# A graph network's edge counting: count copies on GpSimd, more source one-hots on ScalarE

### What does this kernel compute?

```python
# layer 0, attention over the edges
e = leaky_relu(s[row] + t[col]); m = segment_max(e, row)
ex = exp(e - m[row]); att = ex / segment_sum(ex, row)[row]
agg = segment_sum(att[:, None] * h[col], row)
out = silu(agg) @ base_w.T + einsum('nip,oip->no', b_splines(agg), spline_w)
x = layernorm(x + out)
# layer 1, plain sum over the edges
agg = segment_sum(x[src], dst)
h = relu((agg + x) @ W1 + b1) @ W2 + b2
x = layernorm(x + batchnorm(h) + x)
```

### What was edited?

Three things change. ScalarE makes every third source one-hot from group 14 on (14, 17, ..., 167: 52 of them, where it was 15, 19, ..., 167: 39), 9 groups ahead instead of 6. For the first nine blocks the 16-bit counts are no longer read from PSUM by ScalarE but copied by GpSimd from `stage_h` in SBUF. The PSUM banks come free after the penalty instead of after the third read, and `stage_h` is written again only when GpSimd's copy of the block before is done.

```diff
-SHARED_FROM, SHARED_EVERY, SHARED_AHEAD = 15, 4, 6
+SHARED_FROM, SHARED_EVERY, SHARED_AHEAD = 14, 3, 9
...
@@ gpsimd
             pool.wait_ge(wa_ready, 2 * FT)
-            pool.memset(crc[:, :, N:], 0).then_inc(padded, 1)
+            pool.memset(crc[:, :, N:], 0)
+
+            for b in range(J - 1):
+                pool.wait_ge(fast.staged, b + 1)
+                pool.tensor_copy(crc[:, :, block_columns(b)], stage_h[:, :, 0:BW * CB]).then_inc(counts_kept, 1)
...
@@ scalar, take_block(b)
                 if b:
                     act.wait_ge(side_ready, side("turn", b - 1, len(ROUNDS) - 1) + 1)
-                else:
-                    act.wait_ge(padded, 1)
+                at_least(act, counts_kept, b)
                 act.activation(by_bank(stage_h[:, :, 0:BW * CB]), counts(b % 2), ACT.Copy).then_inc(fast.staged, 1)
                 penalty(act, by_bank(pen[:, :, block_columns(b)]), counts(b % 2)).then_inc(fast.pen_ready, 1)
-                copy_counts(act, b, b % 2).then_inc(fast.block_taken, 1)
...
@@ scalar, after the counting loop
+            act.wait_ge(counts_kept, J - 1)
             act.wait_ge(flag_ready, 1)
...
@@ tensor, count(k), at the first piece of a block
-                        at_least(pe, fast.block_taken, b - 1)
+                        at_least(pe, fast.pen_ready, b - 1)
...
@@ tensor, twice after the counting loop
-            pe.wait_ge(fast.block_taken, J - 1)
+            pe.wait_ge(fast.pen_ready, J - 1)
```

More of the change, by code:

```diff
@@ L319, in gnn_kernel @@
         flag_ready = sem("flag_ready")
-        padded = sem("padded")
+        counts_kept = sem("counts_kept")
         off_ready = sem("off_ready")
```

### What does the profiler show before the change?

The page is one execution under the profiler, slowest core; times in us unless marked ns, Lnnn a source line. Parts: engine busy times, 40 slices in busy tenths (PEclk is TensorE's granted clock), DMA queues, the critical chain, the costliest instruction groups (busy, mean ns, idle before and its releaser), DMA issues.

```text
span 622.9 us, 7963 instructions
## 1 busy us (share of the span) xinstructions
PE 551.6 (89%) x2819; PEld 463.8 (74%) x2819; DVE 466.5 (75%) x995; ACT 425.1 (68%) x655; POOL 7.1 (1%) x27
## 2 busy tenths in 40 slices
PE   5678675699999689999999999999999989999991
PEld 2446442589999568888778867777888889999991
DVE  6899889787877578898999799999789372203274
ACT  2388999667665987678776879997983274334354
POOL 1000000000000000000000000000000020000000
PEclk9777998699999879999999999999999999999996
DMA  8100000610000700000000220000002100000005
GB/s 236 8 2 1 1 1 2 239 66 2 1 0 1 279 26 0 1 0 1 2 0 2 81 88 1 1 0 2 2 0 68 46 22 1 2 1 2 0 1 164
DMA packets 12372, 21.04 MB, mean 34 GB/s; under 512 B 2492, under 2 KB 5734, under 8 KB 12331
## 3 DMA queue, kind: packets, MB, share of 16 engines
q1 hardware_dynamic: 12331, 20.51, 10.4%
HBM read 17.95 MB, written 2.56 MB: 33 GB/s over the span
## 4 chain that ended last, share of the span: by engine, by line
PE 66%; DVE 24%; ACT 6%; issue 2%; DMA 1%; ACTq 0%; SPq 0%; DVEq 0%
PE ps L1691 11%; PE ps L1693 11%; PE ps L1692 11%; DVE oh_key L1073 5%; PE ps L1726 4%; PE ps L1727 4%; PE ps L1651 3%; PE ps L1653 3%; PE ps L1652 3%; PE ps L1666 3%; PE ps L1739 3%; PE ps L1741 3%; PE ps L1740 3%; DVE oh_src L1066 3%; DVE covered L459 2%
## 5 line engine op out<-in xcount | busy, mean ns | idle before, releaser
L1691 PE MATMUL ps<-wh,bh 128*125 128x512 f32 x360 | 148.0, 411 | 10.0 <-DVE wl L1271 6.3
L1693 PE MATMUL ps<-wh,bl 128*125 128x512 f32 x360 | 143.5, 399 | 0.0
L1692 PE MATMUL ps<-wl,bh 128*125 128x512 f32 x360 | 143.2, 398 | 0.0
L1691 PEld LDWEIGHTS ps<-wh,bh 128*125 128x125 f32 x360 | 67.8, 188 | 27.0 <-DVE wl L1271 8.2
L1693 PEld LDWEIGHTS ps<-wh,bl 128*125 128x125 f32 x360 | 67.7, 188 | 17.3
L1692 PEld LDWEIGHTS ps<-wl,bh 128*125 128x125 f32 x360 | 67.8, 188 | 14.6
L1541 PE MATMUL ps<-oh_key,oh_src 125*128 125x230 f16 (+24 forms) x315 | 54.6, 289 | 23.5 <-ACT oh_src L693 14.7
L838 ACT ACTIVATE wh<-ps 128x512 fp32r<-128x512 f32 x46 | 27.5, 597 | 51.0 <-PE ps L1693 49.6
L1541 PEld LDWEIGHTS ps<-oh_key,oh_src 125*128 125x128 f16 x315 | 27.6, 109 | 42.2 <-DVE oh_key L1073 34.4
L1281 DVE TENSOR_TENSOR bl<-duo,bh 128x1250 fp32r<-128x1250 f32 x36 | 52.2, 1450 | 0.9 <-ACT bh L846 0.9
L1271 DVE TENSOR_TENSOR wl<-ps,wh 128x512 fp32r<-128x512 f32 x46 | 31.4, 683 | 26.4 <-ACT wh L838 26.2
(11 more groups left out here) (187 smaller groups left out, 1132.9 us busy)
## 6 DMA issues: line engine op xcount, KB each, us to landing
raw<-in_L_gnn_spline_w SPq DMA_DIRECT2D x5, 2048.0 KB, 8.5
x_f<-in_x SPq DMA_DIRECT2D x1, 2240.0 KB
base<-in_L_gnn_base_w SPq DMA_DIRECT2D x6, 256.0 KB, 9.2
w_st<-in_L_gnn_W SPq DMA_DIRECT2D x1, 1024.0 KB, 6.1
w1f<-in_L_gnn_W SPq DMA_DIRECT2D x1, 1024.0 KB, 5.2
w2f<-in_L_gnn_W SPq DMA_DIRECT2D x1, 1024.0 KB, 5.3
out<-x_f SPq DMA_DIRECT2D x1, 896.0 KB
out<-x_f SPq DMA_DIRECT2D x1, 672.0 KB
```

Source lines behind the costliest of these rows:

```text
L1691: pe.matmul(o, high, wh[q % 2][:, :], start=start, stop=False)
L1692: pe.matmul(o, high, wl[q % 2][:, :], start=False, stop=False)
L1693: last = pe.matmul(o, low, wh[q % 2][:, :], start=False, stop=stop)
```

### How long did it take before?

| | |
|---|---|
| time before, median of 3 | 624.03 us (623.33 to 624.09) |
| time of the profiled execution | 624.67 us |
| span of the profiled execution | 622.9 us |
| busy: TensorE, VectorE, ScalarE, GpSimd | 551.6, 466.5, 425.1, 7.1 us |
| busy from 26 to 64 us (38 us): TensorE, VectorE, ScalarE | 28.45, 37.58, 34.14 us |
| busy from 67 to 90 us (23 us): TensorE, VectorE, ScalarE | 14.49, 23.00, 21.91 us |
| chain that ended last | TensorE 66%, VectorE 24%, ScalarE 6% |

### What was expected?

The prediction took VectorE to bound the counting stage: 9.1 us lost to GpSimd copies, less 2.2 us of one-hots and 1.5 us of waits, gave +5.4 us, so 629.4 us, 8 times in 10 between 619 and 636.

### What happened to the run time?

New time over old: 1.0058, so slower.

The changed kernel took 627.48 us (median, 625.42 to 627.84), the kernel before beside it 624.06 us: 3.4 us slower, a ratio of 1.0058 with an interval of 1.0044 to 1.0072. The two profiled executions lie only 2.5 us apart: 627.2 against 624.67 us, with spans of 625.4 and 622.9 us. What the traces add up to is to be held against these 2.5 us.

A forecast was written before the change was run, and what follows sets the result against it.

The forecast's parts named there:

- VectorE sets the pace of the counting stage: Counting stage, about 8 to 106 us: VectorE hardly idles except 5.0 us; time it saves or loses lands in full.
- The two engines exclude each other for a copy's length: GpSimd and VectorE at SBUF: each of nine copies, 1.3 us, holds VectorE up; two cost nothing, 9.1 us lost.
- 13 source one-hots off VectorE save 2.2 us: VectorE in the counting stage: 13 source one-hots go to ScalarE, at 0.17 us each in the chain, 2.2 us saved.
- ScalarE's load was called even: ScalarE in the counting stage: gains 10.4 us of one-hots, loses nine count copies of 11.2 us, about even.
- 1.5 of the 5.0 us of waits for the penalty go: VectorE before the largest-value operation: longer lead and PSUM banks free one copy earlier take 1.5 us off the wait.
- The sum: Whole kernel: 9.1 us lost less 2.2 and 1.5 us saved, +5.4 us, so 629.4 us; slower had chance 0.56.
- The other side: GpSimd copies don't hold VectorE up, or only where it waits: about 619.5 us; faster had chance 0.34.

### Why was the prediction right?

The main cause of the slowdown: each GpSimd copy of 125x1260 that falls on a busy VectorE makes one of its operations 1.0 us longer (1.24 to 1.30 us instead of 0.24 or 0.30), while VectorE sets the pace. Seven of the nine copies did so, 7.0 us in all. With the copies moved to DMAs out of two staging buffers (the conversion to integers left out) the same kernel took 622.62 us instead of 627.48, and was 1.2 us faster than the kernel before. With each copy made twice it took 635.95 us.

The 3.4 us can be walked through in measured steps, each against the kernel before: the copies taken off ScalarE at no price to VectorE (DMA copies, old sharing), -3.7 us; the new sharing on top of that, +2.5 us; GpSimd in place of the DMAs, +4.6 us. The last is less than 7.0 us because a VectorE that is held up comes later to the penalty and waits less for it, 3.0 us instead of 5.6.

Step by step:

- **VectorE sets the pace of the counting stage.** The forecast rested on this, and it held: stretching VectorE's operations by 9.2 us more, in the run with doubled copies, moved the time by 8.5 us. Its waits for ScalarE's penalty must be counted in: with the new sharing and the copies left on ScalarE, no operation was stretched, VectorE waited 10.7 us instead of 5.0, and the kernel took 4.9 us more than before.
- **The two engines exclude each other for a copy's length; two of nine copies cost nothing; 7 x 1.3 = 9.1 us lost.** The mechanism and the counts were right: exactly seven one-hots were stretched, and two copies fell into waits for the penalty. That two are free was luck in part: it takes a VectorE that is already waiting for the penalty, and with the old sharing only one copy was free and eight one-hots were stretched. The size was too high: the loss was 1.0 us each, so 7.0 us, for a copy that itself takes 1.24 us when it gets in at once. Why it is 0.2 us less than the copy's length, no run took apart. The Trainium skill, "SBUF — State Buffer", section "Who interferes with whom", says of GpSimd and a VectorE instruction in a two-port mode that whichever issues first gets the pair of ports that they share for the whole instruction, while the other blocks. The traces agree with the exclusion: beside a copy of 102.76 to 104.00 us stands a one-hot of 102.80 to 104.05 us. That it is the ports, and in which mode the one-hots ran, no row shows.
- **13 source one-hots off VectorE save 2.2 us.** The kernel made 118 of them on VectorE instead of 131, as forecast, and this part lies on VectorE's path. Its size was not measured alone; with the copies on DMAs, the new sharing let the last key one-hot begin 2.4 us later although VectorE waited 4.1 us more, which leaves 1.7 us for it. But the second half of the sharing was taken as free: ScalarE's load was called even, since 10.4 us came and 11.2 us went. It was VectorE that paid for them, by later penalties. With the copies on DMAs the new sharing lost 2.5 us against the old one. Beside the GpSimd copies it seemed to win, 627.48 us with it and 628.79 us without it, but the intervals of the two ratios (1.0044 to 1.0072, 1.0051 to 1.0105) overlap.
- **1.5 of the 5.0 us of waits for the penalty go.** They fell from 5.0 to 3.0 us (now 1.8 and 1.2 us before the first and the second segment of the largest-value operations). This was ascribed to a longer lead and to banks that come free earlier. The lead is not what did it: with the copies on DMAs and the sharing as before the waits fell to 1.5 us, and the new sharing, with its longer lead, raised them to 5.6 us. Whether the 1.5 us come from the banks or from the lighter ScalarE, no run took apart. In the changed kernel it is VectorE's coming later to the wait that keeps them at 3.0 us.
- **The sum.** Forecast: 9.1 - 2.2 - 1.5 = +5.4 us. By the traces: 7.0 - 2.2 - 2.0 = +2.8 us; the last key one-hot began 2.6 us later (108.4 against 105.8 us), and the profiled executions lie 2.5 us apart. The medians differ by 3.4 us, mostly because the profiled execution of the kernel before was 0.6 us above its median. The forecast of 629.4 us was 1.9 us too high.
- **How much of the nearness is luck.** Two errors partly cancelled. The GpSimd copies were put at 9.1 us and cost 4.6 us of time against copies that hold nothing up. All else was put at -2.2 - 1.5 = -3.7 us and came to -1.2 us, since the load on ScalarE has a price of its own. That is 4.5 us too much and 2.5 us too little.
- **The other side: about 619.5 us if the copies hold nothing up.** Where they held nothing up with the same sharing, as DMAs, the kernel took 622.62 us, 3.1 us more than that. Only with the old sharing did it come near, 620.09 us.

The same reckoning for all runs: stretched operations and waits for the penalty during the counting, both on VectorE, against where the last key one-hot begins and the time over that of the kernel before in the same comparison.

| kernel | stretched, us | waits for the penalty, us | last key one-hot, us | time, us |
|---|---|---|---|---|
| before | 0 | 5.0 | 105.8 | 0 |
| changed | 7.0 | 3.0 | 108.4 | +3.4 |
| each GpSimd copy made twice, new sharing | about 16 | 2.6 | 117.7 | +12.2 |
| GpSimd copies, old sharing | about 8 | 1.1 | 109.2 | +5.1 |
| new sharing, copies on ScalarE | 0 | 10.7 | 110.0 | +4.9 |
| DMA copies, one staging buffer, new sharing | 0 | 8.1 | 107.4 | +1.6 |
| DMA copies, two buffers, new sharing | 0 | 5.6 | 103.7 | -1.2 |
| DMA copies, two buffers, old sharing | 0 | 1.5 | 101.3 | -3.7 |

The sum of the two middle columns, with 2.2 us taken off where the sharing is new, puts the kernels in the order of their last one-hots, but for two neighbours (8.5 us with 110.0, about 9.1 us with 109.2). Behind the last key one-hot every profiled kernel needs nearly the same, 516.2 to 517.7 us to the end of its span (517.1 before, 517.0 changed), so nearly the whole difference arises in the counting stage.

### What carries over to other kernels?

Before work goes to an idle GpSimd, ask whether the busy engine beside it is VectorE. Here each GpSimd copy of 1.24 us was paid on VectorE with 1.0 us, and only those that fell into VectorE's own waits were free. This was seen beside 16-bit one-hots in SBUF and one 32-bit operation with two SBUF inputs; other kinds were not tried. Look for it in the timeline, not in the means: three of 96 source one-hots took five times their length, and the mean of the group moved by 14%. And when two engines have nearly equal load (here VectorE 37.58 and ScalarE 34.14 of the 38 us from 26 to 64 us, before the change), work moved from the pace-setter to the other comes back as a wait of the pace-setter; the waits have to be summed with the busy time.

### What did the runs show of the hardware?

- VectorE's operations follow each other without a gap, and yet GpSimd got in between them within about half a microsecond: its copies took 1.24 to 1.78 us in all three kernels that had them, with starts and ends on GpSimd only roughly known.
- The custom largest-value operation on two SBUF inputs is held up as well, not only the 16-bit one-hots: with doubled copies one of its ten 125x375 operations took 1.57 us beside a copy (at 111.60 us), and the mean of the ten was 640 ns, where it is 541 ns without GpSimd copies.
- A copy of 307.6 KB from SBUF to SBUF by DMA, in rows of 252 bytes, took 9.04 us in one place of the chain and 6.05 us in another, from the staging write to the landing, where GpSimd takes 1.24 us. It stretched nothing on VectorE (245 ns mean), and with a second staging buffer (rows of 250 bytes) no instruction waited for it during the counting.
